# Attention block on one core: joined orders in the early steps, and the last half batch in two token tiles

### What is the reference?

```python
xn = _layernorm(x)                                  # per token
kqv = xn @ Wqkv + bqkv                              # q, k, v of 16 heads
scores = einsum('bsnh,btnh->bnst', k, q) / 4        # upper triangle kept, -10000 below it
attn = softmax(scores, axis=2)
out = einsum('bnkq,bknh->bqnh', attn, v).reshape(b, s, 256) @ Wo + bo
ffn = einsum('bsi,oi->bso', fp8_round(xn), weight * weight_scale)
return x + out + ffn
```

### What does the change do?

There are three parts. First, work for batch 0 leaves step 0: DVE clips x ahead of the loop and takes its magnitude, the copy of the fp8 weight and the bias sum in step -1; POOL rounds x and adds the residual of batch 0 ahead of the loop, and the residual of batch 1 after the last mask of step 0. Second, DVE reads the rest of q after the third maximum of a step, not before it. Third, step 7 has its own order on PE and ACT, and the second half of the last batch goes from the products to the output in two tiles of 128 tokens, each with its own PSUM places and its own store.

```diff
-FIRST, LAST = -1, B + 1
+FIRST, LAST = -1, B
...
+        last_o = [ps2[:, 512 * t:512 * t + S] for t in range(TB)]
+        last_norm_o = [ps1[:, 0:P], bank["B"][:, 0:P]]
+        last_proj = [pso[:, 0, 0], ps1[:, 512:512 + D]]
...
# SP, after the loop
+            for t in range(TB):
+                sp.wait_ge(last_y_ready, t + 1)
+                sp.dma_start(out[B - 1, t * P:t * P + P], y[:, 1, t]).then_inc(out_landed[1], 16)
...
# POOL
                     causal(n, 1)
-                    if st.like == 0:
-                        round_x(0, 0)
-                        pool.wait_ge(out_bias_ready, 1)
-                        for g in range(3):
-                            pool.wait_ge(x_landed[g], 16)
-                        residual(0)
                     causal(n, 2)
...
-                if st.has(1) and st.like > FIRST:
+                if st.has(1) and st.like > 0:
                     residual(n + 1)
                 if st.has(0):
                     causal(n, 5)
+                if st.like == 0:
+                    residual(1)
...
+            round_x(0, 0)
+            pool.wait_ge(out_bias_ready, 1)
+            for g in range(3):
+                pool.wait_ge(x_landed[g], 16)
+            residual(0)
             all_steps(pool, run)
...
# ACT
+            def no_next_batch(st):
+                n = st.n
+                exponentials(st, n, 0)
+                exponentials(st, n, 1)
+                o_out(n - 1, 1)
+                oT_out(st, n - 1, 0, "A")
+                for i in range(2, SLOTS):
+                    exponentials(st, n, i)
+                o_out(n, 0)
+                oT_out(st, n - 1, 1, "A")
+
+            def last_half():
+                b, half = B - 1, 1
+                act.wait_ge(o_mm, 2 * b)
+                for t in range(TB):
+                    act.wait_ge(pv_mm, SLOTS * b + 5 + t)
+                    act.activation(o_raw[:, half, :, t * P:t * P + P], pso[:, half, :, t * P:t * P + P],
+                                   ACT.Copy).then_inc(last_o_ready, 1)
+                    if t == 0:
+                        oT_out(Step(B), b, 0, None)
+                for t in range(TB):
+                    act.wait_ge(last_oT_mm, t + 1)
+                    act.activation(oT[:, b % 2, half, t * P:t * P + P], last_norm_o[t], ACT.Copy).then_inc(last_oT_ready, 1)
...
# DVE
+            def last_half():
+                b, half = B - 1, 1
+                for t in range(TB):
+                    heads = slice(HALF * t, HALF * t + HALF)
+                    dve.wait_ge(last_o_mm, t + 1)
...
+                    dve.tensor_tensor(o_sum[:, half, heads], last_o[t].rearrange("p (h d) -> p h d", h=HALF)[:, :, 0:NVC],
+                                      o_masked[:, t, HALF * half:HALF * half + HALF, :], ALU.add).then_inc(last_norm, 1)
...
+                    if t == 0:
+                        add_up(Step(B), B - 2, 0)
...
+                for t in range(TB):
+                    dve.wait_ge(last_proj_mm, t + 1)
+                    dve.tensor_tensor(y[:, 1, t], last_proj[t], y1[:, 1, t], ALU.add).then_inc(last_y_ready, 1)
...
-                if st.like == 0:
+                if st.has(1):
+                    maxima(st, n + 1, 1)
+                if st.like == FIRST:
                     dve.wait_ge(w8_mm, 1)
                     dve.tensor_copy(w8T[:], pso[:, 0, 1].bitcast(BF16).rearrange("p (k o) -> p k o", k=KT)).then_inc(w8T_ready, 1)
-                    dve.wait_ge(bias_mm, 2)
-                    dve.wait_ge(proj_landed, 2 * 16)
-                    dve.tensor_tensor(out_bias[:], pso[:, 1, 0], bo_all[:], ALU.add).then_inc(out_bias_ready, 1)
-                    clip_x(0, 0)
                     magnitude_x(0, 0)
-                if st.has(1):
-                    maxima(st, n + 1, 1)
                 if st.has(1) and FIRST < st.like < EARLY:
                     clip_x(n + 1, 1 - p)
+                if st.has(1):
+                    maxima(st, n + 1, 2)
                 if st.does("xT"):
                     rest1(n + 2, p, "q", "B")
-                if st.has(1):
-                    maxima(st, n + 1, 2)
...
                     masked_part(n, p)
+                if st.like == FIRST:
+                    dve.wait_ge(bias_mm, 2)
+                    dve.wait_ge(proj_landed, 2 * 16)
+                    dve.tensor_tensor(out_bias[:], pso[:, 1, 0], bo_all[:], ALU.add).then_inc(out_bias_ready, 1)
...
+            clip_x(0, 0)
             all_steps(dve, run)
...
# PE
             def last_step(st):
...
+                b, half = n - 1, 1
+                transpose_norm_o(st, b, 0)
                 project_o(before, n - 2, 0)
-                values(st, n - 1, 1 - p, SLOTS - 1)
+                project_o(before, n - 2, 1)
+                transpose_last_o(0)
+                pe.wait_ge(last_o_ready, 1)
+                values(st, b, 1 - p, SLOTS - 1)
+                pe.wait_ge(oT_ready, 2 * b + 1)
+                for t in range(TB):
+                    pe.matmul(last_proj[t], oT[:, b % 2, 0, t * P:t * P + P], wo_sb[:, 0], start=True, stop=False)
+                transpose_last_o(1)
+                for t in range(TB):
+                    pe.wait_ge(last_norm, 3 * t + 3)
+                    pe.transpose(last_norm_o[t], o_tok[:, half, t, :], ident[:]).then_inc(last_oT_mm, 1)
+                for t in range(TB):
+                    pe.wait_ge(last_oT_ready, t + 1)
+                    pe.matmul(last_proj[t], oT[:, b % 2, 1, t * P:t * P + P], wo_sb[:, 1],
+                              start=False, stop=True).then_inc(last_proj_mm, 1)
...
+            def no_next_batch(st):
+                n, p = st.n, st.par
+                phase2(st, n, p, 0)
+                phase2(st, n, p, 1)
+                for j in range(SLOTS // 2, SLOTS):
+                    values(st, n - 1, 1 - p, j)
                 transpose_norm_o(st, n - 1, 0)
-                transpose_o(st, n - 1, 1, None)
-                project_o(before, n - 2, 1)
-                project_o(st, n - 1, 0)
+                phase2(st, n, p, 2)
+                phase2(st, n, p, 3)
+                values(st, n, p, 0)
+                transpose_o(st, n - 1, 1, "A")
+                phase2(st, n, p, 4)
+                values(st, n, p, 1)
+                phase2(st, n, p, 5)
+                pe.wait_ge(quant_pool, 2 * n + 2)
+                tokens_by(take(st, "A", "ffn"), xq[:, p], w8T[:]).then_inc(ffn_mm, 1)
+                suffix(st, n, p)
+                values(st, n, p, 2)
                 transpose_norm_o(st, n - 1, 1)
-                project_o(st, n - 1, 1)
+                values(st, n, p, 3)
+                transpose_o(st, n, 0, "B")
+                values(st, n, p, 4)
```

More of the change, by code:

```diff
@@ L271, in build @@
         out_landed = [sem(f"out_landed{p}") for p in range(2)]
+        last_o_ready, last_o_mm, last_norm = sem("last_o_ready"), sem("last_o_mm"), sem("last_norm")
+        last_oT_mm, last_oT_ready = sem("last_oT_mm"), sem("last_oT_ready")
+        last_proj_mm, last_y_ready = sem("last_proj_mm"), sem("last_y_ready")
         read = {"xT": (xT_ready, 1, 1), "q": (rest_ready, 2, 1), "k": (rest_ready, 2, 2),
@@ L403, in _ @@
             all_steps(sp, run)
-            for par in range(2):
-                sp.wait_ge(out_landed[par], 16 + 16 * B // 2)
+            for t in range(TB):
+                sp.wait_ge(last_y_ready, t + 1)
+                sp.dma_start(out[B - 1, t * P:t * P + P], y[:, 1, t]).then_inc(out_landed[1], 16)
+            sp.wait_ge(out_landed[0], 16 + 16 * B // 2)
+            sp.wait_ge(out_landed[1], 16 + 16 * (B // 2 - 1 + TB))
         @block.gpsimd
@@ L581, in xT_out @@
                 act.activation(xT[:, par], bank["B"][:].rearrange("p (k s) -> p k s", k=KT), ACT.Copy).then_inc(xT_ready, 1)
+            def no_next_batch(st):
[20 more added lines that the diff above has]
+                    act.activation(oT[:, b % 2, half, t * P:t * P + P], last_norm_o[t], ACT.Copy).then_inc(last_oT_ready, 1)
             def run(st):
                 n, p = st.n, st.par
+                if st.like == B:
+                    last_half()
+                    return
+                if st.like == B - 1:
+                    no_next_batch(st)
+                    return
                 if st.has(0):
@@ L611, in run @@
                     exponentials(st, n, 4)
-                if st.like == B - 1:
-                    exponentials(st, n, 5)
                 if st.has(-1):
@@ L798, in add_up @@
                 dve.tensor_tensor(y[:, par], src, y1[:, par], ALU.add).then_inc(y_ready, 1)
+            def last_half():
[3 more added lines that the diff above has]
+                    dve.wait_ge(last_o_mm, t + 1)
+                    dve.wait_ge(masked_ready, 2 * b + 2)
+                    dve.tensor_tensor(o_sum[:, half, heads], last_o[t].rearrange("p (h d) -> p h d", h=HALF)[:, :, 0:NVC],
+                                      o_masked[:, t, HALF * half:HALF * half + HALF, :], ALU.add).then_inc(last_norm, 1)
```

(31 more changed lines are left out.)

### Where does the old version spend its time?

The page is one execution under the profiler, slowest core; times in us unless marked ns, Lnnn a source line. Parts: engine busy times, 40 slices in busy tenths (PEclk is TensorE's granted clock), DMA queues, the critical chain, the costliest instruction groups (busy, mean ns, idle before and its releaser), DMA issues.

```text
span 207.4 us, 4702 instructions
## 1 busy us (share of the span) xinstructions
PE 177.3 (85%) x1677; PEld 137.6 (66%) x1677; DVE 162.9 (79%) x344; ACT 98.4 (47%) x169; POOL 122.6 (59%) x245
## 2 busy tenths in 40 slices
PE   4667483788949999999999999999999969997892
PEld 4546372676728778777878788778876847864571
DVE  2899969799793799879978997899699974860551
ACT  2534121174525643764377537654764463456510
POOL 6710700169991599359936993698379838455400
PEclk9999968599997999999999999999999996999999
DMA  5799999104600371137013511470146000010002
GB/s 167 221 318 200 226 219 208 30 2 131 180 0 3 85 196 38 52 93 201 24 54 103 159 54 55 111 201 7 54 124 188 28 28 0 6 40 16 0 3 101
DMA packets 23673, 20.35 MB, mean 98 GB/s; under 512 B 2547, under 2 KB 23395, under 8 KB 23651
## 3 DMA queue, kind: packets, MB, share of 16 engines
q1 hardware_dynamic: 23651, 20.06, 37.8%
HBM read 3.48 MB, written 2.10 MB: 27 GB/s over the span
## 4 chain that ended last, share of the span: by engine, by line
PE 56%; DVE 11%; POOL 9%; SPq 8%; DMA 5%; issue 4%; ACT 4%; ACTq 0%; POOLq 0%
SPq L358 8%; PE pso L988 6%; PE ps L963 6%; PE bankB L1021 6%; PE bankA L1075 6%; PE bankB L1013 5%; DVE row_max L730 4%; PE pso L994 4%; POOL probs L462 3%; PE ps L935 3%; DMA k_stack<-k_parts 3%; PE bankB L1042 2%; DVE q_rest L755 2%; PE ps L940 2%; PE ps L942 2%
## 5 line engine op out<-in xcount | busy, mean ns | idle before, releaser
L462 POOL TENSOR_SCALAR_AFFINE_SELECT probs<-probs 128x256 f32<-128x256 f32 x128 | 52.6, 441 | 60.5 <-ACT probs L531 60.4
L730 DVE TENSOR_REDUCE row_max<-ps 128x4 f32<-128x1024 f32 (+1 forms) x48 | 58.1, 1216 | 10.1 <-PE ps L942 8.1
L531 ACT ACTIVATE probs<-ps 128x1024 f32<-128x1024 f32 x48 | 49.0, 1025 | 33.6 <-PE ps L963 27.2
L940 PE MATMUL ps<-k_stack,q_stack 96*128 96x128 bf16 x128 | 19.6, 230 | 2.2 <-DVE row_max L730 2.2
L963 PE MATMUL ps<-q_stack,k_stack 99*128 99x256 bf16 x128 | 20.1, 282 | 0.9 <-issue 0.6
L942 PE MATMUL ps<-k_stack,q_stack 125*128 125x128 bf16 x128 | 19.5, 229 | 0.0
L555 ACT ACTIVATE o_raw<-pso 128x512 f32<-128x512 f32 x16 | 9.6, 597 | 19.2 <-PE pso L994 19.2
L935 PE MATMUL ps<-k_stack,q_stack 125*128 125x128 bf16 x128 | 10.5, 228 | 9.2 <-DMA k_stack<-k_parts 5.8
L988 PE MATMUL pso<-probs,v_sb 128*32 128x256 f32 x256 | 17.7, 386 | 0.3 <-POOL probs L462 0.3
L1013 PE MATMUL bankB<-xT,wqk_sb 128*128 128x256 f32 x64 | 15.9, 391 | 2.0 <-ACT xT L581 2.0
L935 PEld LDWEIGHTS ps<-k_stack,q_stack 125*128 125x128 bf16 x128 | 8.2, 102 | 13.0 <-DVE row_max L730 6.2
(11 more groups left out here) (130 smaller groups left out, 353.8 us busy)
## 6 DMA issues: line engine op xcount, KB each, us to landing
q_stack<-q_parts SPq DMA_DIRECT2D x48, 128.0 KB
k_stack<-k_parts SPq DMA_DIRECT2D x48, 128.0 KB
out_dram<-y SPq DMA_DIRECT2D x8, 256.0 KB, 2.1
x_all<-in_L_attn_x_dram SPq DMA_DIRECT2D x1, 1536.0 KB, 8.6
k_stack<-fixed_k SPq DMA_DIRECT2D x3, 256.0 KB
q_stack<-fixed_q SPq DMA_DIRECT2D x3, 256.0 KB
x_all<-in_L_attn_x_dram SPq DMA_DIRECT2D x2, 256.0 KB, 2.8
wqkv_sb<-in_L_attn_Wqkv_dram SPq DMA_DIRECT2D x1, 512.0 KB, 3.6
```

What stands on the lines that cost most here:

```text
L462: ins = pool.affine_select(out=v[:, lo:lo + 2], in_=v[:, lo:lo + 2], compare_op=ALU.is_ge, fill=0.0, base=0, pattern=[[0, 2], [1, P]], cha ...
L531: act.activation(probs[:, i, :], ps[:], ACT.Exp, scale=SCALE).then_inc(exp_done, 1)
L730: dve.tensor_reduce(dst, src, AX_X, ALU.max).then_inc(max_done, 1)
L940: pe.matmul(ps[:, h * S:h * S + P], q_stack[0:PROD, b % STACKS, hh, P:S], k_stack[0:PROD, b % STACKS, hh, 0:P], start=True, stop=True)
```

### What were the times without the change?

| What | Value |
|---|---|
| median of 2 runs | 208.11 us (207.31 to 208.9) |
| profiled execution, its own time | 209.59 us |
| its span in the profile | 207.4 us |
| PE busy | 177.3 us (85%) |
| DVE busy | 162.9 us (79%) |
| POOL busy | 122.6 us (59%) |
| ACT busy | 98.4 us (47%) |
| mean granted TensorE clock | 0.959 of full speed |
| chain that ended last, by engine | PE 56%, DVE 11%, POOL 9%, SP queue 8%, DMA 5% |

### What did the forecast say?

The prediction took POOL's chain of waits to set the end of step 0, with smaller waits in steady steps and the end. Gains of 4.7 + 0.8 + 1.3 = 6.8 us from 208.1 gave 201.3 us, range 198.3 to 204.6.

### Did it help?

Change in run time: -3.4%.

The changed kernel took 201.5 us (median of 11 executions, 199.57 to 204.61) against 208.37 us before (10 executions, 207.09 to 212.35). The ratio is 0.966 with a 95% interval of 0.961 to 0.971: some 3.4% faster. The medians are over all executions, the ratio over the fast ones alone (those within 1.5% of the fastest of their kernel), so the two can differ. The profiled execution took 202.62 us, with a span of 200.7 us; the one before took 209.59 us, with a span of 207.4 us.

What follows compares the result with a forecast made beforehand.

Steps and rivals of the forecast that it cites:

- 4.7 us at the start: Step 0: moving some 6 us of POOL work away gains 3.7 us at the last mask and 1 us from the clock.
- 0.8 us in the steady steps: Steady steps: removing PE's 0.28 us wait for the row maximum gains at most 1.7 us over six steps, counted as 0.8.
- 1.3 us at the end: Step 7 and output: earlier masks and halved operations, against last products standing behind both batch 6 projections, together gain 1.3 us.
- the 3.7 us at the last mask of step 0: End of step 0: with POOL relieved, the last mask falls near 58 us instead of 61.9, gaining 3.7 us.
- The 1 us for the clock behind the last mask: Last products of batch 0: they take 1.08 us at a low clock, later steps 0.62; 1 us expected from the clock.
- DVE's added work in step -1: Step -1: about 1.7 us of work taken in by DVE lies mostly in waits for the stack transfers.
- "about 4": Kernel end, o_raw to y after the last products: halved operations bring 5.6 us to about 4.
- The other side: Delayed first maxima, a batch 2 stack wait and longer PE list (2 us) leave 210 us; slower by over 2%: 0.04.

### Why was the prediction right in the sum and wrong in the parts?

The forecast was 201.3 us and the time is 201.5 us. But it was built as 4.7 us at the start, 0.8 us in the steady steps and 1.3 us at the end, and the traces before and after show 2.3, 1.8 and 2.3 us in these places (and 0.2 us in a stretch of step 6 that goes with the clock). The start was reckoned too high, the two others too low, and that the errors cancelled is luck. There is no one main cause: the 6.7 us between the two spans come from three changes of about equal size. Each was run alone, against 208.3 us before: the early work took 204.97 us, the rest of q behind the third maximum 206.31 us, the new end 206.32 us.

**The start, forecast 4.7 us, measured 2.3 us between the two traces.** The cause named was right: POOL worked on x_sum, xq and xb between the masks of step 0 while PE waited 2.27 us for the last mask. With only POOL's list put back into the changed kernel, which then took 203.37 us, PE waits 2.0 us for POOL again and the projection of q in step 1 starts at 65.43 us. In the three traces with POOL's work moved it starts at 63.42 to 64.38 us, in the five without at 65.05 to 65.96 us, 1.8 us between the means.

The step that failed is the 3.7 us at the last mask of step 0, which was to end near 58 us and not at 61.9 us. It ends at 60.8 us, 1.1 us earlier. The chain before has the third and the last of the six masks of this step:

```profile
48.91 1.63 POOL probs L462 x4
...
60.45 1.45 POOL probs L462 x4
```

The kernel after: the third mask on the chain; POOL's waits from 38 to 64 us (in total, times, longest); the last two masks, and behind them the residual of batch 1:

```profile
49.03 1.85 POOL probs L474 x4
```

```profile
POOL probs L474 <- ACT probs L544: 9.1, 3, 4.2
```

```profile
58.38 2.43 POOL L474 TENSOR_SCALAR_AFFINE_SELECT probs<-probs 128x256 f32<-128x256 f32 x6
...
60.78 1.45 POOL L496 TENSOR_TENSOR xb<-x_all,out_bias 128x256 f32<-128x256 f32 x2
```

Of the 6 us taken from POOL, 4.7 us stood between the second and the third mask (44.24 to 48.91 us). They became idle time: POOL now waits 4.2 us there for ACT's exponential, which begins at 47.94 us where it began at 45.55 us, and the third mask starts at 49.03 us, no sooner than before. In the two other traces with POOL's work moved it starts at 48.46 and 49.55 us, in the five without at 48.02 to 49.95 us. So the time came from the 1.46 us of xb of batch 1, which stood directly ahead of the last mask. The prediction had said that PE and ACT need their own time, but it let ACT come as early as before. Of the 2.4 us by which the exponential comes later in the changed kernel's trace, 1.8 us are a low clock: the projection of q in step 0 took 3.78 us where it had taken 1.97 us. Two kernels with the start unchanged show that too, so it is no certain cost of the change. With the early work alone the clock was full there, but the first stack transfer came 2.4 us later. What the third mask would gain in an execution with neither is not shown.

The 1 us for the clock behind the last mask did come: from the last products of batch 0 to the projection of q in step 1 it is 2.47 us (61.15 to 63.62) and not 3.93 us (62.03 to 65.96), 1.5 us less. Two of the five kernels without the moved work have 2.5 us there as well, so this gain, too, is not the same in every execution.

The prediction also said that DVE's added work in step -1 lies mostly in waits for the stack transfers. In all four traces with that work moved, PE's last wait before phase 1 of batch 1 is for DVE's row maximum (1.56 to 1.96 us, 1.96 us in the changed kernel), not for the transfer, which had ended it in three of the other four. Still, DVE's work alone shows no cost: with POOL's list put back and DVE's work moved, the stretch from the first to the second batch's phase 1 is 9.77 us, and it is 8.87 to 11.39 us in the four without any of it. What no term had is a cost of POOL's moved work in step -1: in the three traces that have it the stretch is 10.7 us, and 0.5 us of that is one small DVE instruction ahead of the next maxima, which takes 0.70 us beside POOL's rounding of x and 0.17 us in the five others.

In the changed kernel's trace (waits of PE, 37 to 66 us):

```profile
PE ps L1001 <- DVE row_max L771: 2.0, 1, 2.0
PE ps L1001 <- DMA k_stack<-k_parts: 0.7, 1, 0.7
```

**The steady steps, forecast 0.8 us, measured 1.8 us.** The prediction took a wait of 0.28 us in each of six steps, at most 1.7 us, and then halved it for safety, without a row that called for it. That the bound of 1.7 us is nearly what came is luck in part. The wait stands in five steps, 1.4 us of idle time, but it cost 0.44 us each: phase 1 starts 1.78 us after the projection ahead of it without the wait and 2.22 us with it, since without a wait the matmuls of the two overlap. Five times 0.44 us is 2.2 us, and some 0.1 us a step is lost again later in the step. With this one swap alone the steady stretch is 1.7 us shorter (102.70 us, not 104.38 us), and a step takes 20.1 us and not 20.4 us, in every kernel that has it.

**The end, forecast 1.3 us, measured 2.3 us.** Three readings were right. The masks of step 7 end some 3 us earlier, counted from the start of its phase 2 on the chain (196.76 - 184.45 = 12.3 us before, 189.00 - 180.06 = 8.9 us after). The last products do stand behind both projections of batch 6: they end 14.35 us after that start, hardly sooner than before (14.74 us). And what follows them shrinks from 5.61 us to 4.09 us, where "about 4" was forecast. But the sum of the 1.3 us was never worked out term by term: 0.4 us at the last products, 1.5 us behind them and 0.4 us in the shorter last store, which was left out, make the 2.3 us. What the prediction did not see is that the two tiles bring nothing where they stand: the order of step 7 alone, with the last half in one piece, took 206.12 us and has the same 29.61 us from the values of step 6 to the end as the whole new end, because there the last products end 12.37 us after the start of phase 2. The 1.5 us that the tiles save behind the products and the 0.4 us in the store are what their place behind two projections costs.

**The other side.** The way to a slower kernel that the prediction named had three parts. The work moved to step -1 did delay the maxima, by the 0.5 us above. A wait for the stack of batch 2 in the freed time did appear (0.7 us in the changed kernel) but it is short; it is 0.7 and 1.0 us in two kernels with the start unchanged too, so it is not shown to come from the change. The longer list before the last products cost 2 us against the order alone, as was feared, but that was paid for by what the tiles save.

### What carries over to other kernels?

A wait of a quarter of a microsecond that stands in every step, on an engine with no other wait, is worth its whole count: count the steps in the trace, multiply it out and do not discount it. Here it was worth more than its idle time, because work that need not wait overlaps with what stands ahead of it. Work that an engine does for later, standing in its list between things that another engine waits for now, is best moved to where that engine idles. But before counting it all as gain, look at when the next thing in that list could start without it: here 4.7 us of work became 4.2 us of waiting, and only the 1.46 us directly ahead of the last mask came off. And when a last step gets both a new order and a finer split, try the order alone: here it had all of the gain, and the split, placed where it was, paid for itself and no more.

### What did the runs show of the hardware?

At the end of step 0 the granted clock of TensorE followed PE's waits. In the three traces in which PE waited 2.0 to 2.3 us for POOL's last mask, ending near 62 us (the kernel before, the kernel with the rest of q moved alone, the changed one with POOL's list put back), the mean granted clock from 62 to 66 us was 0.60, 0.57 and 0.63, that is, mostly the lower of its two levels, 1.2 GHz; in the five others it was 1.00, also in the two that waited 0.8 and 1.0 us there. The rows of the kernel with POOL's list put back (window, its length, busy us of each engine, then the clock, DMA share and GB/s):

```profile
58.00:62.00 4.00, 2.01 (x36) 0.99 (x33) 3.97 (x8) 1.03 (x1) 3.93 (x9) 0.95 0.00 0
62.00:66.00 4.00, 4.00 (x30) 3.21 (x24) 1.39 (x3) 2.25 (x4) 0.00 (x0) 0.63 0.02 4
66.00:70.00 4.00, 4.00 (x32) 3.45 (x31) 2.75 (x6) 2.58 (x6) 1.46 (x4) 1.00 0.12 28
```

The Trainium skill, "TensorE: Matmul & The Clock Gate", section "What's actually happening", says that "the default state is throttled, and activity releases the throttle"; these rows agree, low behind the wait and full again after a stretch of work.

At the start the clock also differs between traces without a part of the change that goes with it. The projection of q in step 0 took 1.97 to 1.99 us in three traces (before, and two with one part changed) and 3.15 to 3.78 us in the five others, two of which have the start as before. The changed kernel, windows of the same kind:

```profile
39.00:43.00 4.00, 3.98 (x24) 2.51 (x22) 3.50 (x9) 1.64 (x3) 0.79 (x2) 0.50 0.00 0
43.00:47.00 4.00, 4.00 (x13) 2.95 (x12) 1.14 (x3) 1.35 (x4) 0.77 (x2) 0.51 0.01 3
```

PE is busy all but 0.02 us of the two windows and still at half clock. The same happens in step 6, where the stretch to the values took 3.6 us in four traces and 4.9 to 5.3 us in four. These two places alone make some 3.5 us (1.8 and 1.7 us) between executions, as much as half of what the change gained, so the whole time of a single execution of each kernel would not have told the parts apart; the cuts at the same places did. What sets where the low clock falls in an execution stays open.

POOL's work can hold up a DVE instruction. In step -1 of the kernel after, POOL's xq and DVE's e_arg; then the same e_arg of the kernel before, where POOL is idle:

```profile
33.48 1.45 POOL L489 TENSOR_TENSOR xq<-x_sum,x_big 128x256 bf16<-128x256 f32 x2
33.56 0.70 DVE L785 TENSOR_SCALAR e_arg<-neg 128x16 f32<-128x16 f32 x1
```

```profile
32.42 0.17 DVE L744 TENSOR_SCALAR e_arg<-neg 128x16 f32<-128x16 f32 x1
```

It takes 0.70 us in all three traces in which it starts 0.08 us behind POOL's xq, and ends about when the first of the two xq does (1.45 us for both). It takes 0.17 us in the five others, one of them the changed kernel with nothing but POOL's list put back. Not every overlap does this: at 52.17 us of the kernel after, during POOL's split of q, e_arg took 0.16 us. Why is not shown.
